# Late key stores, swapped buffer homes and a later query chain in a fused attention and expert kernel

**Profile.** The page is one execution under the profiler, slowest core; times in us unless marked ns, Lnnn a source line. Parts: engine busy times, 40 slices in busy tenths (PEclk is TensorE's granted clock), DMA queues, the critical chain, the costliest instruction groups (busy, mean ns, idle before and its releaser), DMA issues.

```text
span 315.1 us, 6076 instructions; the slowest of 8 cores (306.5 to 315.1 us)
## 1 busy us (share of the span) xinstructions
PE 268.1 (85%) x2394; PEld 204.7 (65%) x2394; DVE 261.6 (83%) x458; ACT 212.9 (68%) x229; POOL 206.1 (65%) x145
## 2 busy tenths in 40 slices
PE   1869899999898994477988888888888669999996
PEld 1758788888787882233655555555555458888885
DVE  1799978898797987399999999999999996676641
ACT  3350462741536358499999999999999966876632
POOL 8369574575576668369778888889988862452221
PEclk9997998998999999598999999999999955999999
DMA  5820299997699757354778887744340049940000
GB/s 156 210 110 2 72 209 191 187 205 186 161 188 215 130 112 149 50 99 84 178 178 183 189 189 186 179 80 81 78 80 2 0 166 287 328 148 2 1 2 17
DMA packets 21954, 41.51 MB, mean 132 GB/s; under 512 B 3811, under 2 KB 17798, under 8 KB 21254
## 3 DMA queue, kind: packets, MB, share of 16 engines
q1 hardware_dynamic: 10918, 31.09, 42.5%
q10 hardware_dynamic: 11008, 10.03, 16.0%
HBM read 29.72 MB, written 10.16 MB: 127 GB/s over the span
## 4 chain that ended last, share of the span: by engine, by line
DVE 45%; PE 23%; DMA 18%; ACT 6%; issue 4%; SPq 3%; ACTq 1%; POOL 0%; DVEq 0%; POOLq 0%
DVE s L1098 32%; DMA ctxc<-in_ctx 9%; PE pacc L953 5%; DMA kT_parts<-turned 4%; DMA kT<-turned 3%; ACT turned L532 2%; PE pgu L84 2%; PE pgu L86 2%; PE pgu L85 2%; DMA ident<-in_eye 2%; PE pgu L895 2%; ACT e L600 2%; DVE kint L1034 2%; PE ps L813 1%; DVE pT L1120 1%
## 5 line engine op out<-in xcount | busy, mean ns | idle before, releaser
L1098 DVE TENSOR_SCALAR_CACHE_REDUCE s<-ps 128x1024 f32<-128x1024 f32 (+2 forms) x112 | 118.1, 1106 | 7.3 <-PE ps L813 7.2
L481 POOL TENSOR_SCALAR pT<-words 128x2048 bf16<-128x2048 uint8 (+1 forms) x56 | 86.8, 1574 | 16.8 <-ACT words L608 16.7
L600 ACT ACTIVATE e<-s,bias,sq 128x6404 uint8<-128x6404 f32 x15 | 85.9, 5725 | 3.1 <-DVE bias L1089 3.0
L813 PE MATMUL ps<-kT,qT 128*128 128x512 bf16 (+1 forms) x208 | 64.7, 389 | 21.5 <-DVE s L1098 12.1
L426 POOL TENSOR_TENSOR kr<-kq 128x1024 f32<-128x1024 f32 (+1 forms) x13 | 24.4, 1873 | 31.6 <-DVE kq L1041 31.5
L813 PEld LDWEIGHTS ps<-kT,qT 128*128 128x128 bf16 x208 | 13.9, 99 | 42.4 <-DVE s L1098 27.2
L523 ACT ACTIVATE vT<-pv,bv 128x512 f32<-128x512 f32 (+1 forms) x25 | 15.7, 675 | 37.4 <-PE pv L86 36.7
L84 PE MATMUL pk<-wkv_hi,ctx_hi 128*128 128x256 f32 x94 | 31.8, 338 | 4.7 <-DVE kint L1034 4.6
L851 PEld LDWEIGHTS po<-v,pT 128*128 128x128 bf16 (+1 forms) x832 | 27.5, 97 | 10.5 <-DVE pT L1120 2.7
L834 PEld LDWEIGHTS pw<-ident,e 128*128 128x128 f32 x192 | 24.3, 145 | 13.3 <-ACT e L625 2.3
L834 PE MATMUL pw<-ident,e 128*128 128x128 f32 x192 | 30.0, 281 | 3.3 <-ACT e L625 1.7
(11 more groups left out here) (188 smaller groups left out, 623.2 us busy)
## 6 DMA issues: line engine op xcount, KB each, us to landing
w<-in_experts SPq DMA_DIRECT2D x16, 768.0 KB, 7.7
kT_parts<-turned ACTq DMA_DIRECT2D x12, 768.0 KB, 10.0
kT<-kT_parts SPq DMA_DIRECT2D x14, 600.4 KB, 6.2
ctxc<-in_ctx SPq DMA_DIRECT2D x11, 512.0 KB, 9.1
kT<-turned SPq DMA_DIRECT2D x24, 48.0 KB, 7.4
wkv<-in_Wkv SPq DMA_DIRECT2D x2, 256.0 KB, 5.1
ctxc<-in_ctx SPq DMA_DIRECT2D x2, 256.0 KB, 4.1
kT_parts<-turned ACTq DMA_DIRECT2D x1, 390.0 KB, 8.5
```

The lines of the kernel that those rows point to most:

```text
L481: nc.gpsimd.tensor_scalar(*unpacking(u % 2, g), 1.0, 0.0, ALU.mult, ALU.add).then_inc(unpacked, 1)
L600: nc.scalar.activation(e8[:, u % 2, :], s[:, u % 2, :], ACT.Exp, bias=bias[:, u % 2:u % 2 + 1], scale=sq[:, u:u + 1], accum_out=sums[:, u: ...
L813: mm = nc.tensor.matmul(ps[:, piece_buffer(u, c), b - a:b - a + m], qT[:, u, :], kT[:, u % 2, b:b + m], start=True, stop=True)
L1098: nc.vector.tensor_scalar(s[:, j, a:a + w], ps[:, piece_buffer(u, c), 0:w], 1.0, None, ALU.mult, ALU.max, accum_out=smax[:, j, c:c + 1]).t ...
```

**Timings so far.**

| | before |
|---|---|
| time, median of 3 runs (us) | 317.79 (314.92 to 322.13) |
| profiled execution: its time (us) | 316.97 |
| profiled execution: span of the slowest core (us) | 315.1 |
| spans of the 8 cores (us) | 306.5 to 315.1 |
| busy share PE / DVE / ACT / POOL | 85% / 83% / 68% / 65% |
| chain that ended last: DVE / PE / DMA / ACT | 45% / 23% / 18% / 6% |
| VectorE's score copies L1098 in that chain | 32% |
| mean granted TensorE clock, slowest core | 0.947 |

**Task.**

```python
q = LN(x) @ Wq + bq; k, v = split(ctx @ Wkv + bkv)      # 16 heads of 16, 6,404 keys
q = fq_sym(q / 4, per row and head); k = fq_sym(k, per key and head); v = fq_sym(v, per channel over all keys)
a = fq_unsigned(softmax(q @ k.T), per row)              # fq_*: rounding to 8 bits and back
x = x + tanh(g_xattn) * ((a @ v) @ Wp + bp)
h = LN(x)                                               # 64 experts of width 64, the best 8 per row, one shared expert
x = x + tanh(g_ffn) * (sum_top8(p_e * ((silu(h @ Wg_e) * (h @ Wu_e)) @ Wd_e)) + shared(h))
```

**Patch.** The stores of the last two chunks (11 and 12) are issued by SP instead of ScalarE, behind the small transfers of all chunks and after those of the last two have landed. `v` moves to the zone of the value projection `vT0`, and `words` and `e8` to the zone that holds `turned`; the waits for the stores and the small transfers move with them, from GpSimd's unpacking of `v` to ScalarE's first write of `words` (behind the exp of head 1), and GpSimd's unpacking now waits for the rounding of the values. The turning of value tiles starts two score pieces later and ends at the same one. The query chain (normalising, turning, projecting, quantising) goes one chunk later, and its three stores are issued by SP in front of the load of chunk 12 rather than by ScalarE in chunk 6.

```diff
-             [("v", [P, H, VT, HD], BF16)],
+             [("words", [P, 2, NC, P], U32), ("e8", [P, 2, NK], U8)],
...
-            ([("vT0", [P, NK], F32)], [("e8", [P, 2, NK], U8), ("words", [P, 2, NC, P], U32)],
+            ([("vT0", [P, NK], F32)], [("v", [P, H, VT, HD], BF16)],
...
-        VTURNS = [0] * 2 + [1] * NC
+        VTURNS = [0] * 4 + [1] * 4 + [2, 1, 2] + [1] * 4
...
+        def store(queue, c):
+            queue.wait_ge(turned_taken, c + 1)
+            queue.dma_start(kT_d[:, :, :, c * KC:c * KC + width(c)].rearrange("g p t n -> p t g n"),
+                            turned[:, c % 2, :, :, 0:width(c)]).then_inc(stored[c % 2], 16)
...
@@ SP
-                if c == 11:
+                if c == NC - 2:
+                    sp.wait_ge(q_taken, 1)
+                    for part in range(PARTS):
+                        sp.dma_start(qT_d[:, :, part, :].rearrange("g p n -> p g n"),
+                                     qturn[:, :, :]).then_inc(q_stored, 16)
+                if c == NC - 1:
                     sp.wait_ge(q_stored, 16 * PARTS)
                     sp.wait_ge(made, 3)
                     sp.dma_start(qT[0:QR, :, :], ...).then_inc(q_loaded, 16)
             for c in range(NC - 4, NC):
                 near(c)
+            for c in range(NC - LATE_STORES, NC):
+                sp.wait_ge(near_in[c % 2], 16 * NEAR * (c // 2 + 1))
+            for c in range(NC - LATE_STORES, NC):
+                store(sp, c)
             for b in range(2):
                 sp.wait_ge(stored[b], 16 * len(range(b, NC, 2)))
             for u in range(2, 5):
                 load_head(u)
@@ GpSimd
-            for b in range(2):
-                pool.wait_ge(stored[b], 16 * len(range(b, NC, 2)))
-                pool.wait_ge(near_in[b], 16 * NEAR * len(range(b, NC, 2)))
+            pool.wait_ge(v_rounded_act, len(VPS) + 1)
...
-            pool.wait_ge(v_rounded_act, 3)
@@ ScalarE
-                    act.wait_ge(q_taken, 1)
-                    for part in range(PARTS):
-                        act.dma_start(qT_d[:, :, part, :].rearrange("g p n -> p g n"),
-                                      qturn[:, :, :]).then_inc(q_stored, 16)
...
             take_turned(NC - 2)
-            store(NC - 2)
...
                 if n == 1:
                     take_turned(NC - 1)
-                    store(NC - 1)
...
             exp(1)
+            for b in range(2):
+                act.wait_ge(stored[b], 16 * len(range(b, NC, 2)))
+                act.wait_ge(near_in[b], 16 * NEAR * len(range(b, NC, 2)))
             for u in range(2, H - 1):
                 take_packed(u - 2)
                 exp(u)
```

More of the change, by code:

```diff
@@ L33 @@
 NEAR = 2
+LATE_STORES = 2
 PARTS = 3
@@ L533, in take_turned @@
                                pt[:, :, :, :].bitcast(U32)[:, :, :, 0:w]).then_inc(turned_taken, 1)
[L535 to L538, removed]
             act.wait_ge(wk_in, 16)
@@ L550, in _ @@
             nc.scalar.copy(kq[:, 0], kint[:, :, :]).then_inc(k_first, 1)
-            act.wait_ge(qsteps, VAR1)
-            nc.scalar.activation(ln[:, 1:2], ln[:, 0:1], ACT.Sqrt).then_inc(root, 1)
             act.wait_ge(bv_in, 16)
@@ L556, in _ @@
                     take_turned(1)
-                    store(1)
+                    store(act, 1)
                 take_v(c)
                 if c == 1:
+                    act.wait_ge(qsteps, VAR1)
+                    nc.scalar.activation(ln[:, 1:2], ln[:, 0:1], ACT.Sqrt).then_inc(root, 1)
+                if c == 2:
                     act.wait_ge(hT_turned, 1)
@@ L563, in _ @@
                     split_high(c + CTXS)
-                if c == 6:
+                if c == 7:
                     act.wait_ge(q_turned, 1)
@@ L576, in _ @@
                     take_turned(c if c > 1 else 0)
-                    store(c if c > 1 else 0)
+                    store(act, c if c > 1 else 0)
             take_turned(NC - 2)
-            store(NC - 2)
             act.wait_ge(vsteps, 3)
@@ L753, in _ @@
                     project_k(c)
-                if c == 2:
+                if c == 3:
                     pe.wait_ge(bk_in, 32)
@@ L759, in _ @@
                     mm.then_inc(hT_turned, 1)
-                if c == 3:
+                if c == 4:
                     pe.wait_ge(hT_ready, 1)
@@ L771, in _ @@
                 project_v(c - 1)
-                if c == 7:
+                if c == 8:
                     pe.wait_ge(qint_ready, 1)
@@ L1023, in quantise @@
                 scale = kscale if c else kscale_first
-                peak = amax_near if 5 <= c < NC - 1 and c != 7 else amax
-                if c == 8:
+                peak = amax_near if 6 <= c < NC - 1 and c != 8 else amax
+                if c == 9:
                     dve.wait_ge(q_taken, 1)
@@ L1056, in _ @@
                 if c == 0:
-                    normalise_x()
                     split_low(2)
                 if c == 1:
+                    normalise_x()
+                if c == 2:
                     finish_h()
-                if c == 4:
+                if c == 5:
                     dve.wait_ge(q_ready, 1)
@@ L1064, in _ @@
                     q.then(nc.vector.tensor_reduce(qmax, qh, AX.X, ALU.max, apply_absolute_value=True))
-                if c == 5:
+                if c == 6:
                     q.then(nc.vector.tensor_scalar(qscale[:, :], qmax, 1.0 / 127.0, 4 * QMIN, ALU.mult, ALU.max))
```

**Predicted.** VectorE's gapless score copies from head 1 on were taken to pass any delay to the end; head 2 about 3 us later less 1.7 gave about 1 us more, no change: 318.5 us, range 313.0 to 323.5.

**Effect.** The edit cost 1.4% of the run time.

The changed kernel is slower by about 1.4%: 319.22 us (median of 4 runs, 318.89 to 323.05) against 316.36 us for the kernel before (4 runs, 313.77 to 322.13); the ratio is 1.0141, 95% interval 1.0079 to 1.0202. The ratio leaves disturbed runs out and so is not the quotient of the two medians. The profiled execution took 323.05 us, with spans of 314.5 to 320.9 us on the 8 cores (before 306.5 to 315.1).

A forecast was written before the change was run, and what follows sets the result against it.

The forecast's parts named there:

- the landing of the last small transfer: Head 0: with the stores held back, the last small transfer takes at most 4 us, not 8.10, freeing about 4 us.
- the end of the wait for the stores: In front of head 2's load: the wait for all stores was taken to end at 132.14 us in the kernel before.
- the late stores landing: Before head 2's load: the stores start near 127.5 us, need about 9 to 10 us and land near 137.
- That 3: In front of head 2: its first copy comes about 3 us later than 140.93 us, as a new wait.
- its 6.8 us for the load: Load of head 2: 0.6 us to issue and 6.2 us to land, reaching near 143.8 us.
- The strongest other case: Late stores drain as slowly as before, some 13 us; head 2 starts near 147, kernel 324 us; slower by over 2%: 0.10.
- that credit: ScalarE, on the chain: three query store issues of 0.56 us each go away, saving about 1.7 us at most.
- The bystanders: Moved query steps on VectorE bring little; the swap of homes takes a wait from GpSimd that is off the path.

**Why the prediction was right, and where its sum was short.**

Where nothing else is said, times here are means of the 8 cores of one profiled execution, counted from head 0's first score copy (VectorE's first copy of that head's scores out of PSUM).

**The main cause.** The change trades one wait for another. Held back, the last two key stores have landed in the scratch in HBM only after 15.46 us, where they had landed after 10.74. The load of head 2, which needs all of them, is issued after 15.48 us instead of 11.63, on every core within 0.02 us of the last store's landing. VectorE then stands idle for 7.8 us in front of head 2, where it had not waited before. With the two stores alone put back on ScalarE the kernel took 1.0033 times the time before (0.9988 to 1.0077) instead of 1.0141 (1.0079 to 1.0202), and that idle time fell to 0.1 us.

**What is won.** The forecast put the landing of the last small transfer at 4 us at most, down from 8.10, freeing about 4 us. On the slowest core it lands in 2.07 us (1.9 or 2.0 at the median of the last two on every core, 3.7 to 6.9 before), and head 0 now takes 7.8 us where it took 12.6: 4.8 us won. Right, and a little better than said. The Trainium skill, page "DMA: Bandwidth & Descriptors", section "Queues, rings and completion order", says that each DMA engine goes round the queues that have work, a packet at a time. By that a small transfer waits its turn beside stores on another queue, and as far as it goes the trace agrees: the same 24.4 KB took 8.10 us beside them and 2.07 us with them issued behind it.

**A wait that was read wrongly.** The forecast took 132.14 us, the issue of head 2's load on the slowest core of the kernel before, for the end of the wait for the stores. That load also waits for head 0's scores, and they came last: their last matmul ended at 132.05 (start 131.44, 0.61 us long). The last store was issued at 122.68 and landed 8.5 us later, near 131.2. From the timeline and the page of that core:

```profile
118.65 0.94 DVE L1098 TENSOR_SCALAR_CACHE_REDUCE s<-ps 128x772 f32<-128x772 f32 x1
...
122.68 0.59 ACTq L537 DMA_DIRECT2D kT_parts<-turned  x1
```

```profile
kT_parts<-turned ACTq DMA_DIRECT2D x1, 390.0 KB, 8.5
```

On all 8 cores of the kernel before the stores had landed only 0.7 to 1.1 us ahead of the load. So even with the stores as early as before, faster small transfers could have brought head 2 forward by no more than some 2.0 us, and not by the 4.8 won in head 0. That is an estimate: 20.52 us to head 2's first copy before, less 10.74 to the stores' landing and 7.76 from the load's issue to that copy in the changed kernel.

**What is lost.** The forecast had the late stores landing 9 to 10 us after their issue, the load of head 2 some 7 us later, and head 2 starting about 3 us later than before. Measured: 9.6 us from the stores' first issue to that of the load, and from there 7.76 us to the first copy; head 2's first copy comes after 23.2 us instead of 20.5, which is 2.7 us later. The load had 1.13 us of slack before (20.52 less 11.63 to its issue, less those 7.76), so of its 3.84 us of delay 2.71 show. That 3 came so close to 2.7 is in part luck, as misses nearly cancel. The forecast let the stores start 8.9 us after head 0's first copy (127.5 less 118.65), and they started after 5.9; its 6.8 us for the load was 1 us short; and it compared with the slowest core alone, where head 2's first copy had come after 22.3 us (140.93 less 118.65) and not after the mean of 20.5.

The strongest other case was that the two stores drain as slowly as before, some 13 us. From first issue to last landing they took 10.1 us before, issued 3.4 us apart, and 9.6 as changed, issued 0.7 us apart: hardly faster. The 13 fits the stretch from the first issue to the load on the slowest core (119.31 to 132.14 us), which head 0's scores ended and not the stores. The profiled execution took 323.05 us, near the 324 of that case, but for another reason: on its slowest core head 0's first copy came at 124.61 us, and head 2's 22.4 us later.

**What was credited and did not come.** The forecast took off 1.7 us for three issues of the query's stores that ScalarE no longer makes on the chain, and so came to about 1 us more in all. That step failed. With the query chain alone put back, issues and all, head 0's first copy came 116.7 us from the start; with it moved, in three other kernels (stores back on ScalarE; no wait for the small transfers; head 2's load cut in two), at 116.6 to 116.9. Nothing is gained there that these runs can show. The chain that had named those issues is that of one core; they measure 1.5 us together there (the second 0.56), and the context load behind them took 10.37 us:

```profile
80.87 0.41 ACTq L570
...
81.92 0.56 ACTq L570
...
85.36 10.37 DMA ctxc<-in_ctx
```

**The sum.** Without that credit the forecast would have been 3 us more, near the 2.7 by which head 2's first copy moved away from head 0's. The ratio says 1.4%, which of 316 us is 4.5 us, with an interval from 2.5 to 6.4: 2.7 lies in it, at its lower end. So the forecast of 318.5 us, 0.7 below the measured 319.22, is nearer than its sum deserves: it started from a median of 317.79 in 3 runs, which became 316.36 with a fourth. In the profiled execution another 1.8 us lie ahead of head 0's first copy (119.4 us from the start instead of 117.6); the three kernels just named, with the same later query chain, start it at 116.6 to 116.9, so the change does not have to cost them. Whether the changed kernel loses anything beyond the 2.7 us is open.

**The bystanders.** The swapped homes and the later value tiles were forecast to be off the path. With both kept and the stores put back the kernel is at 1.0033 (0.9988 to 1.0077); they cost nothing that shows. ScalarE's new wait for the stores, behind the exp of head 1, did not hold it up either: on the slowest core of the changed kernel the last store had landed at 139.49 us, and that exp ended at 153.83. Taking the wait for the stores away from GpSimd's unpacking of the values was meant to let the stores come late; it wins no time by itself, and late stores with the old wait were not tried.

**What to carry to other kernels.**

Before a transfer is moved out of the way of a small one, follow it to its own reader: here the stores looked off the path, with the reader's slack at 1.1 us and the delay at 3.8. Ask also what the reader waits for next once its last wait is gone: here the stores had landed only 0.7 to 1.1 us before the load went out, so of 4.8 us won some 2.0 could have come through at best. A wait removed by reordering one queue comes back where the delayed transfer is needed, so write down both waits, and cut the late reader where only a part of it needs the late data; with only the last 772 columns of head 2's load left to wait for the late stores the kernel came from 1.0141 (1.0079 to 1.0202) to 1.0028 (0.9975 to 1.0082) of the time before. Where small transfers only have to go ahead, issuing the large ones behind them on the same queue was enough here: without the wait for their landing head 0 still took 7.8 us.

**What the hardware showed beyond that.**

TensorE stood still in front of head 2, and its clock fell with that. By stretches of core 6 of the changed kernel (us; busy time and, in brackets, instructions of TensorE's matmuls, its weight loads, VectorE, ScalarE and GpSimd; granted TensorE clock as a share of full speed, DMA share, GB/s):

```profile
133.00:140.00 7.00, 4.30 (x24) 2.31 (x23) 6.96 (x16) 6.96 (x5) 6.10 (x6) 1.00 0.70 123
140.00:146.00 6.00, 0.00 (x0) 0.00 (x0) 0.02 (x1) 1.19 (x3) 5.70 (x6) 0.75 1.01 170
146.00:150.00 4.00, 3.98 (x15) 2.64 (x16) 2.46 (x6) 2.26 (x2) 1.44 (x2) 0.53 0.39 56
150.00:154.00 4.00, 2.88 (x15) 1.12 (x13) 4.00 (x7) 3.93 (x2) 0.00 (x0) 1.00 0.00 0
```

With no matmul from 140 to 146 us the granted clock averaged 0.75, and 0.53 in the next 4 us, nearly the lower of its two levels (1.2 of 2.4 GHz), with TensorE busy for 3.98 of them; VectorE worked for 2.46 of the 4. What that costs in the end no run here tells apart: from head 2's first copy on the changed kernel took 173.8 us and the kernel before 173.4, and with the stores back on ScalarE, without that wait, it was 173.7. The kernel before shows the same fall in head 0: on its core 7 TensorE, waiting for the small transfers, was busy for 3.32 of 8 us, and in the stretch after that the clock was at 0.52.

```profile
119.00:127.00 8.00, 3.32 (x30) 2.22 (x30) 5.36 (x10) 6.67 (x7) 6.19 (x4) 1.00 0.90 159
127.00:134.00 7.00, 4.00 (x13) 2.34 (x14) 2.94 (x6) 2.48 (x4) 2.47 (x3) 0.52 0.25 42
```

The other surprise is how long the two late stores need, though the small transfers ahead of them on their queue have landed: 6.6 to 11.4 us on the 8 cores of one execution, from their first issue to that of the load that waits for them, for the same 1,158 KB (768 and 390). Why the cores differ is open; that all 8 store at about the same time is the obvious suspect, and no run here tests it.
